# A float32 transformer block: statistics, one MLP unit's bank and one MLP unit's place are changed between attention and MLP

**Profile.** One profiled execution on the slowest core, in us unless ns is written; L12 is line 12 of the kernel. 1 busy time (PEld: TensorE's weight loads), 2 busy tenths in 40 slices (PEclk: granted clock), 3 DMA queues, 4 the chain that ended last, 5 costly groups with the idle time before them and its releaser, 6 DMA issues.

```text
span 240.7 us, 6123 instructions
## 1 busy us (share of the span) xinstructions
PE 216.9 (90%) x2251; PEld 195.9 (81%) x2251; DVE 176.0 (73%) x481; ACT 138.6 (58%) x318; POOL 100.4 (42%) x93
## 2 busy tenths in 40 slices
PE   6499987989999999988987768999999999999993
PEld 5378666778788778876776658999999999999992
DVE  5598979987876788989887166585657885655575
ACT  2225598788989888888966770344343434252400
POOL 3150414129092744724073620638070717162563
PEclk9769999999999999999999997999999999999999
DMA  6999126000000000000000062000101010010102
GB/s 203 294 366 359 35 110 248 0 3 0 1 0 0 0 0 0 4 1 3 3 0 1 3 259 93 0 4 0 44 0 44 8 36 23 21 39 7 45 1 90
DMA packets 9077, 14.12 MB, mean 59 GB/s; under 512 B 688, under 2 KB 7248, under 8 KB 8928
## 3 DMA queue, kind: packets, MB, share of 16 engines
q1 hardware_dynamic: 8496, 13.51, 16.0%
q10 hardware_dynamic: 560, 0.35, 0.6%
HBM read 11.73 MB, written 2.13 MB: 58 GB/s over the span
## 4 chain that ended last, share of the span: by engine, by line
PE 64%; DVE 21%; ACT 6%; DMA 4%; issue 3%; SPq 1%; ACTq 0%; DVEq 0%
PE bank L970 48%; DMA row<-in_rows 4%; PE bank L1032 4%; PE bank L1003 3%; DVE qm_lo L731 2%; ACT wada L319 2%; PE bank L1040 2%; PE bank L1134 2%; PE bank L960 2%; DVE o L740 2%; PE bank L1017 2%; DVE o_lo L746 2%; DVE bn L647 2%; DVE n L701 1%; DVE xhat L680 1%
## 5 line engine op out<-in xcount | busy, mean ns | idle before, releaser
L347 ACT ACTIVATE prob<-bank,col 128x256 f32<-128x256 f32 x64 | 26.7, 472 | 45.2 <-PE bank L970 45.2
L461 POOL TENSOR_TENSOR hid_lo<-prob,hid_hi 128x512 fp32r<-128x512 f32 x16 | 20.8, 1320 | 53.0 <-DVE hid_hi L882 53.0
L970 PE MATMUL bank<-w_hi,hid_hi 128*128 128x256 f32 x128 | 36.9, 288 | 1.5 <-DVE hid_lo L885 1.5
L970 PE MATMUL bank<-xm_hi,w_hi 128*128 128x256 f32 x128 | 36.6, 286 | 1.2 <-ACT wada L319 1.2
L970 PE MATMUL bank<-w_hi,hid_lo 128*128 128x256 f32 x128 | 36.5, 285 | 0.0
L970 PE MATMUL bank<-w_lo,hid_hi 128*128 128x256 f32 x128 | 36.5, 285 | 0.0
L970 PE MATMUL bank<-xm_hi,w_lo 128*128 128x256 f32 x128 | 36.1, 282 | 0.0
L970 PE MATMUL bank<-xm_lo,w_hi 128*128 128x256 f32 x128 | 36.0, 282 | 0.0
L882 DVE CAST hid_hi<-prob 128x512 fp32r<-128x512 f32 x32 | 17.9, 577 | 15.6 <-PE bank L970 15.6
L970 PEld LDWEIGHTS bank<-w_hi,hid_hi 128*128 128x128 f32 x128 | 24.8, 194 | 1.7 <-issue 1.7
L287 ACT ACTIVATE xm<-bank,mod 128x128 f32<-128x128 f32 x64 | 24.0, 461 | 2.6 <-PE bank L960 1.8
(11 more groups left out here) (129 smaller groups left out, 551.1 us busy)
## 6 DMA issues: line engine op xcount, KB each, us to landing
gam<-gammas_scratch SPq DMA_DIRECT2D x4, 512.0 KB, 5.6
gam<-gammas_scratch SPq DMA_DIRECT2D x1, 2048.0 KB, 7.0
out<-xs SPq DMA_DIRECT2D x7, 256.0 KB, 2.2
xs<-in_x SPq DMA_DIRECT2D x3, 512.0 KB, 9.7
wada<-in_wadaT SPq DMA_DIRECT2D x2, 512.0 KB, 10.1
w_raw<-in_wfc1T SPq DMA_DIRECT2D x1, 1024.0 KB, 11.5
gam<-in_wfc2T SPq DMA_DIRECT2D x1, 1024.0 KB, 13.2
xs<-in_x SPq DMA_DIRECT2D x2, 256.0 KB, 5.8
```

Of the source, the lines that this page charges most:

```text
L347: last = nc.scalar.activation(hid[:, n, :], b_h[u][:, t * TOK:(t + 1) * TOK], ACT.Gelu_apprx_tanh, bias=col[:, COL_B1 + n:COL_B1 + n + 1])
L461: return nc.gpsimd.tensor_tensor(dst, whole, hi.bitcast(f32), ALU.subtract)
L970: last = nc.tensor.matmul(dst, a, w, start=start and n == 0, stop=stop and n == len(steps) - 1)
```

**Timings so far.**

- time, median of 3 runs: 241.37 us (239.76 to 244.06)
- profiled execution: time, span: 242.93 us, 240.7 us
- busy in the span: PE, DVE, ACT, POOL: 216.9, 176.0, 138.6, 100.4 us
- mean granted TensorE clock: 0.979 of full speed

**Reference program.**

```python
# x: (16, 128, 256) f32; 16 heads of 16; hidden 1024; ada = silu(cond) @ Wada.T + bada, six vectors of 256 per sequence
qkv = (ln(x) * (scale1 + 1) + shift1) @ Wqkv.T + bias
q, k normalised per head, q times exp(min(scale_mul_log, log 100))
x = x + (softmax(q @ k.T + mask) @ v @ Wproj.T + bproj) * gamma1
h = gelu_tanh((ln(x) * (scale2 + 1) + shift2) @ Wfc1.T + bfc1)
x = x + (h @ Wfc2.T + bfc2) * gamma2
```

**Change tried.** On VectorE, in `body`, `normalise2` of pairs 0 and 1 goes from behind `divide(at, 0)` to ahead of `proj_out(before)`. The statistics of pair 3 go from the end of body 6, and those of pair 4 from the head of body 7, to behind `proj_out` in body 7; those of pair 5 go from the end of body 7 to `late_stats` after `mlp(0)`. The reciprocal roots of pairs 2 to 4 are taken later, after `divide` of pair 7's second half; `late_stats` now covers pairs 5 and 6 after `mlp(0)` and pair 7 after the loop. `split_xm(1)` goes ahead of the first two `split_hid`. On TensorE, `fc1(0, 2)` writes b_t in place of bank 6 and waits for `y_ready` of pair 6 in place of seven of the eight exponentials of pair 7; `fc1(0, 3)` goes ahead of `o_transposes(7, 0)`; `fc1(1, 0)` goes from behind `o_transposes(7, 1)` to ahead of `value_transposes(7, 1)`.

```diff
--- before.py
+++ after.py
@@ -217,6 +217,10 @@
         def zero(off=0):
             return At(None, off)
 
+        def unit_bank(at, u):
+
+            return b_t if at.first() and u == 2 else b_h[u]
+
         def low_wait(eng, at, u):
 
             if u < UN // 2:
@@ -344,7 +348,7 @@
                         low_wait(act, at.ahead(-1), u)
                     for t in range(2):
                         n = 2 * u + t
-                        last = nc.scalar.activation(hid[:, n, :], b_h[u][:, t * TOK:(t + 1) * TOK],
+                        last = nc.scalar.activation(hid[:, n, :], unit_bank(at, u)[:, t * TOK:(t + 1) * TOK],
                                                     ACT.Gelu_apprx_tanh, bias=col[:, COL_B1 + n:COL_B1 + n + 1])
                     last.then_inc(gelu_done.sem, 1)
 
@@ -758,9 +762,9 @@
                 at, after, before = zero(n), zero(n + 1), zero(n - 1)
                 if n < NPAIR - 1:
                     link(norm_sums(after, 1))
-                if look:
-                    x1_ready.wait(dve, zero(look[0]))
-                    link(stats(zero(look[0]), 1))
+                if look is not None:
+                    x1_ready.wait(dve, zero(look))
+                    link(stats(zero(look), 1))
                 if n > 0:
                     divide(before, 1)
 
@@ -784,11 +788,15 @@
                     between()
                 if n == 0:
                     stats_x(3)
+                if n in (NPAIR - 3, NPAIR - 2):
+                    normalise2(zero(n - NPAIR + 3))
                 if n > 0:
                     proj_out(before)
+                if n == NPAIR - 1:
+                    for other in (NPAIR - 5, NPAIR - 4):
+                        x1_ready.wait(dve, zero(other))
+                        link(stats(zero(other), 1))
                 divide(at, 0)
-                if n in (NPAIR - 3, NPAIR - 2):
-                    normalise2(zero(n - NPAIR + 3))
                 if n < NPAIR - 1:
                     qk_low(after, 0)
                 o_low(at, 0)
@@ -796,10 +804,6 @@
                     qk_low(after, 1)
                 if n < NPAIR - 2:
                     norm_sums(zero(n + 2), 0)
-                for other in look[1:]:
-                    x1_ready.wait(dve, zero(other))
-                    link(stats(zero(other), 1))
-
             cond = col[:, COL_COND:COL_COND + KT * B].rearrange("p (k b) -> p k b", k=KT)
             nc.vector.memset(nt[:, 0, :], 1.0).then_inc(s_ones, 1)
             dve.wait_ge(s_ones, 1)
@@ -862,15 +866,14 @@
             nc.vector.tensor_tensor(ada_row[:, :], b_pv[0:B, :], bada_row[:, :], ALU.add).then_inc(s_arow, 1)
             norm_sums(zero(1), 0)
 
-            body(0, ())
+            body(0, None)
             stats_x(4)
             for n in range(1, NPAIR - 4):
-                body(n, ())
-            body(NPAIR - 4, (0,))
-            body(NPAIR - 3, (1,))
-            body(NPAIR - 2, (2, 3))
-            body(NPAIR - 1, (4, 5))
-            link(rstds(1, 4, 12))
+                body(n, None)
+            body(NPAIR - 4, 0)
+            body(NPAIR - 3, 1)
+            body(NPAIR - 2, 2)
+            body(NPAIR - 1, None)
 
 
             def split_hid(at, u):
@@ -917,21 +920,22 @@
                     link(stats(zero(n), 1))
                 link(rstds(1, 2 * first, 2 * last + 2))
 
+            fc1_done.wait(dve, zero())
+            split_xm(zero(1), m_xm, m_hi, m_lo)
             for u in range(2):
                 split_hid(zero(), u)
             divide(zero(NPAIR - 1), 1)
-            fc1_done.wait(dve, zero())
-            split_xm(zero(1), m_xm, m_hi, m_lo)
+            link(rstds(1, 4, 10))
             o_low(zero(NPAIR - 1), 1)
             normalise2(zero(2))
             for u in range(2, UN):
                 split_hid(zero(), u)
             proj_out(zero(NPAIR - 1))
             mlp(zero(), True, True)
-            with dve.Fori(1, NPAIR - 5) as i:
+            late_stats(NPAIR - 3, NPAIR - 2)
+            with dve.Fori(1, NPAIR - 4) as i:
                 mlp(At(i, 0), True, True)
-            late_stats(NPAIR - 2, NPAIR - 1)
-            mlp(zero(NPAIR - 5), True, True)
+            late_stats(NPAIR - 1, NPAIR - 1)
             mlp(zero(NPAIR - 4), True, True)
             mlp(zero(NPAIR - 3), True, False)
             mlp(zero(NPAIR - 2), False, False)
@@ -1062,7 +1066,7 @@
                     gelu_done.wait(pe, at.ahead(-1), u + 1)
                 for t in range(2):
                     cs = slice((2 * u + t) * P, (2 * u + t + 1) * P)
-                    last = accumulate(b_h[u][:, t * TOK:(t + 1) * TOK],
+                    last = accumulate(unit_bank(at, u)[:, t * TOK:(t + 1) * TOK],
                                       split_steps([(w1_hi[:, k, cs], w1_lo[:, k, cs]) for k in range(KT)],
                                                   [(xm_hi[:, k, :], xm_lo[:, k, :]) for k in range(KT)]))
                 last.then_inc(fc1_done.sem, 1)
@@ -1096,7 +1100,7 @@
                     for b in range(2):
                         qk_transposes(after, b)
                 if stage == 3:
-                    p_ready.wait(pe, at, 2 * QUADS - 1)
+                    y_ready.wait(pe, before)
                     fc1(zero(), 2)
                 value_transposes(at, 0)
                 if stage < 2:
@@ -1104,6 +1108,9 @@
                 elif stage == 2:
                     pe.wait_ge(w1_lo_part, W_PARTS)
                     fc1(zero(), 0)
+                elif stage == 3:
+                    p_ready.wait(pe, at)
+                    fc1(zero(), 3)
                 o_transposes(at, 0)
                 if stage == 0:
                     transposes(at.ahead(3), xhat_ready, t_done, (vst_ready, after))
@@ -1115,9 +1122,6 @@
                     qk(at.ahead(2), 1)
                 elif stage == 2:
                     fc1(zero(), 1)
-                else:
-                    p_ready.wait(pe, at)
-                    fc1(zero(), 3)
                 values(at, 1)
 
             def ada(half, done):
@@ -1187,10 +1191,10 @@
             def mlp(at, ahead1, ahead2):
 
                 if ahead1:
-                    for u in range(2):
+                    for u in range(1 if at.first() else 0, 2):
                         fc1(at.ahead(1), u)
                 if at.first():
-                    m_xm.wait(pe, zero(1))
+                    gelu_done.wait(pe, zero(), 3)
                     for b in range(2):
                         proj(last_pair, b)
                 else:
@@ -1204,6 +1208,7 @@
                     fc2(at, u)
 
             last_pair = zero(NPAIR - 1)
+            fc1(zero(1), 0)
             value_transposes(last_pair, 1)
             pe.wait_ge(w2_lo_part, W_PARTS)
             for u in range(2):
```

**Effect.** New time over old: 0.971, so faster.

The changed kernel took 234.48 us, median of 4 runs (234.15 to 235.09), beside 242.61 us for the kernel before. The ratio is 0.971 with a 95% interval of 0.968 to 0.975, so 2.5 to 3.2% faster, some 7 us. Two of the four runs of the kernel before (243.84 and 244.06 us) were slow ones and stand outside the ratio, so it is nearer to 1 than the quotient of the two medians, 0.967.

A forecast was written before the change was run, and what follows sets the result against it. TensorE, busy without a break past the seam, was taken as the bound. Idles 1.0 + 1.2 + 0.8 + 0.7 + 1.3 - 1.0 = 4.0, normalisations 0.3, clock 1.7: 6.0 off 241.4 gives 235.4 us, 233.6 to 237.9 in 8 of 10.

The forecast's parts named there:

- The five idles of TensorE between 131 and 146 us: At the seam: 1.66, 1.21, 0.81, 0.72 and 1.47 us, 5.9 us in all; savings there are kept to the end.
- About 1.0 us of the first idle: TensorE's 1.66 us idle: two statistics move from ahead of VectorE's divide; about 1.0 us goes, the divide stays.
- The 1.21 us: Second idle: it goes, because the third unit in the transposes' bank no longer waits for exponentials; 1.2 us.
- The 0.81 us: Third idle: the fourth unit fills it, but about 1.0 us returns at the split of o before the second values product.
- The 0.72 and 1.47 us: Last two idles: the next pair's first unit covers 0.72; the statistics-and-roots chain leaves the path, saving 1.3 of 1.47.
- 0.3 us from the normalisations: Normalisations leave the path of the query splits: 0.3 us saved.
- The clock stays up at the seam: With fewer gaps the granted clock does not fall behind the last idle: another 1.7 us; otherwise the time is 237.1 us.
- Slower, 243 us: First MLP iterations: moved statistics and roots delay splits, TensorE waits in two, all is given back; over 2% slower 0.04.
- the unit's 0.7 us: The next pair's first unit covers TensorE's 0.72 us idle at the seam, counted as 0.7 us.

**Why the prediction held in its sum and missed in three terms.**

The prediction was 235.4 us, 6.0 us off; measured were 234.48 us and a ratio of 0.971, 6.9 us of 241.4. The main cause: VectorE's statistics and reciprocal roots left the path at the seam. Moved alone they made the kernel 4.1 us faster (237.77 against 241.87 us), and the changed kernel with them put back took 241.34 us, the time of before (241.47 us). In the kernel before TensorE waited behind them at two places. On VectorE two rounds of statistics ran ahead of the divide (rden), and one round with the roots ran ahead of the hidden split (hid_hi):

```profile
127.66 0.73 DVE L647 BATCH_NORM_STATS2 bn<-xs 128x6 f32<-128x256 f32 x2
...
130.63 0.26 DVE L739 RECIPROCAL rden<-bank 128x16 f32<-128x16 f32 x1
...
141.10 0.74 DVE L647 BATCH_NORM_STATS2 bn<-xs 128x6 f32<-128x256 f32 x2
...
144.29 0.43 DVE L882 CAST hid_hi<-prob 128x512 fp32r<-128x512 f32 x1
```

With the statistics moved alone the first idle shrank by 0.76 us, the second (1.47 us) went, and the slow stretch behind it went too (1.76 us): 4.0 us of a span that is 4.0 us shorter. With the statistics put back into the changed kernel the unit pulled forward met a new wait: TensorE idled 3.1 us for the split of the MLP's input, which stood behind three microseconds of statistics and roots.

Point by point:

- *The five idles of TensorE between 131 and 146 us, 5.9 us, are kept to the end when saved, since the MLP has no idle behind them.* Held, with one leak, the last point.
- *About 1.0 us of the first idle goes with the statistics ahead of the divide.* 0.76 us: the idle went from 1.66 to 0.90 us.
- *The 1.21 us goes with the bank.* 1.26 us gained there; with the bank alone put back the idle of 1.21 us returned and the kernel took 235.70 us.
- *The 0.81 us goes and about 1.0 us comes back, as no unit covers the split of o.* It did: a new idle of 1.02 us, and in sum -0.06 us between the two values products.
- *The 0.72 and 1.47 us go, 2.0 us together.* 2.46 us up to the first fc2 matmul. But the prediction gave 0.7 us of it to the next pair's first unit as a gain at the end, and this step failed: with the unit put back the kernel took 234.26 us, no slower. Its 0.71 us is real at the seam and is given back in the first two MLP iterations, where TensorE then loses 0.36 and 0.28 us to VectorE's split of the input.
- *0.3 us from the normalisations.* This term was mis-sized most: 2.03 us by the traces. Moved alone they brought 1.2 us by the ratio, 1.6 by the medians and 2.0 us up to the end of body 6 by the trace. The prediction gave no term to the two waits of TensorE for them, 0.74 and 0.81 us, that are shown below.
- *The clock stays up at the seam, 1.7 us.* It stayed up there, and the two profiled executions differ by 1.52 us here. But the kernel before does not lose this much in every run: of 24 runs, the 14 with a mean granted clock of 0.986 or more took 241.0 us on average, the 10 at 0.979 or less 242.1 us, and the median of all, 241.47 us, lies less than 0.5 us above the first group. So the term of 1.7 us is too large for a median; by how much stays open, as a run's mean clock does not say where the clock fell. The four runs of the changed kernel had 0.981 to 1.0, and its profile shows lower clocks only in the first 18 us and in the last slice. Filling three of the five gaps with idle matmuls did not bring the time down (242.25 us); in the profiled run the clock fell earlier instead.
- *Slower, 243 us, if the bursts of statistics hold back the splits in two MLP iterations.* This happened in one of the two: the statistics stand ahead of the late split at 164 us, which cost 0.28 us. The 0.36 us at 152 us has no statistics ahead of it in the MLP, and it stays, at 0.3 us, when the statistics are put back.

The two waits for the normalisations in the kernel before, on TensorE, ahead of the transposes of xhat in bodies 5 and 6:

```profile
110.52 0.66 PE L960 MATMUL bank<-cst,xhat 128*128 128x128 f32 x4 [0.74 <-DVE xhat L680]
...
125.23 0.66 PE L960 MATMUL bank<-cst,xhat 128*128 128x128 f32 x4 [0.81 <-DVE xhat L680]
```

In the changed kernel each of these transposes starts 0.22 us after the start of the transposes of o ahead of it, in place of 1.12 and 1.20 us. That is 0.90 and 0.98 us, nearly the whole 2.03.

That the sum held is in part luck: the clock's term and the unit's 0.7 us were too large, the normalisations' 0.3 us too small, and these misses partly cancel.

By parts, each against its own runs of before or after: statistics 4.1 to 4.4 us, normalisations 1.2 to 1.6, bank 0.6 to 1.2, unit 0. They make 5.9 to 7.2 us, which holds the 6.9. This is no clean division: the first two were added to the kernel before, the other two taken out of the changed kernel, and the statistics taken out of the changed kernel cost 6.9 us. The fourth unit ahead of the transposes of o, and the input's split ahead of the hidden ones, were not tried by themselves.

**What to carry to other kernels.**

Look in an in-order engine's program for work that nobody needs yet and that stands ahead of what the busiest engine waits for: moving such small instructions (3 us of statistics here) into that engine's own waits was worth more than rearranging the busiest engine. A unit pulled forward on a saturated engine gained nothing here, since the engine that feeds it did not follow (0.71 us won at the seam, 0.64 us lost after it); look for the wait that appears one iteration later before counting such a gain. Where a clock falls in one profile, see over many runs how often it does before the whole of it goes into a sum.

**What the runs showed of the hardware.**

VectorE's normalisation of a pair, two instructions of 128x256 from SBUF, took 1.73 us in the kernel before at 123.44 us, where GpSimd worked beside it for nearly the whole time, 1.15 us at 119.88 us after, beside one GpSimd addition of 0.83 us, and 0.73 us at 144.05 us after, with GpSimd idle. VectorE's timeline before, then VectorE's and GpSimd's after:

```profile
123.44 1.73 DVE L680 TENSOR_SCALAR xhat<-xs,stat,rstd 128x256 f32<-128x256 f32 x2
```

```profile
119.88 1.15 DVE L684 TENSOR_SCALAR xhat<-xs,stat,rstd 128x256 f32<-128x256 f32 x2
...
144.05 0.73 DVE L684 TENSOR_SCALAR xhat<-xs,stat,rstd 128x256 f32<-128x256 f32 x2
```

```profile
120.04 0.83 POOL L483 TENSOR_TENSOR vm<-vst,row 128x256 f32<-128x256 f32 x1 [7.16 <-DVE qkn L724]
```

The Trainium skill, page "SBUF — State Buffer", section "Who interferes with whom", says that VectorE and GpSimd share one pair of ports, taken for a whole instruction, and counts tensor_scalar in its two-port modes among those that can contend. The trace agrees, the more of GpSimd's work beside them the longer the same two instructions took: 0.73, 1.15 and 1.73 us.

The granted clock of the same kernel changed from run to run (0.974 to 1.0 over the 24 runs of before). It fell to 0.50, the lower of its two levels, at the end of idle times of 1.5 to 3.1 us or up to 2 us behind them: in the profiled run of the kernel before at 146 us, in one with three of the gaps filled at 133 us, and with the statistics put back at 130 and 143 us. In the run with the normalisations moved alone it did not fall at the seam at all, with idles of 2.03 and 1.47 us there. The Trainium skill, page "TensorE: Matmul & The Clock Gate", section "What's actually happening", says that the gate follows TensorE's recent activity and is not aligned to the kernel's start. That agrees with a fall that comes in some runs and at different places; no run here shows what decides it.
